# An attention and mixture-of-experts layer: its tail recut and joined, and each token's second returned row added by DMA

**Profile.** The page is one execution under the profiler, slowest core; times in us unless marked ns, Lnnn a source line. Parts: engine busy times, 40 slices in busy tenths (PEclk is TensorE's granted clock), DMA queues, the critical chain, the costliest instruction groups (busy, mean ns, idle before and its releaser), DMA issues. The chain is left out here.

```text
span 2246.1 us, 47392 instructions
## 1 busy us (share of the span) xinstructions
PE 2159.2 (96%) x13613; PEld 1935.4 (86%) x13613; DVE 1636.6 (73%) x4587; ACT 1279.3 (57%) x2779; POOL 859.2 (38%) x1030
## 2 busy tenths in 40 slices
PE   8999999999999999999999999999999999869996
PEld 6899999898888999898898998988899998759985
DVE  5777777778777777778777777777777776655557
ACT  4555555555655555656455556566555555526654
POOL 3333333334335333333244333342363333354454
PEclk9999999999999999999999999999999999789998
DMA  3001000010002100100002000100010000234453
GB/s 107 15 19 37 20 19 19 20 39 20 15 15 68 33 19 19 34 20 20 15 25 68 19 19 20 39 20 15 20 58 19 19 14 15 65 98 123 124 182 110
DMA packets 96596, 92.43 MB, mean 41 GB/s; under 512 B 7592, under 2 KB 87992, under 8 KB 96408
## 3 DMA queue, kind: packets, MB, share of 16 engines
q1 hardware_dynamic: 89928, 72.40, 11.0%
q0 software_dynamic: 6480, 17.77, 2.1%
HBM read 66.07 MB, written 24.07 MB: 40 GB/s over the span
## 5 line engine op out<-in xcount | busy, mean ns | idle before, releaser
L1037 POOL TENSOR_SCALAR probs<-probs,inverse 128x128 f32<-128x128 f32 (+7 forms) x512 | 383.6, 751 | 790.7 <-DVE inverse L961 790.2
L878 ACT ACTIVATE probs<-banks,shift 128x128 f32<-128x128 f32 (+7 forms) x512 | 379.6, 742 | 257.2 <-DVE shift L955 253.1
L884 ACT ACTIVATE probsT_high<-turnP 128x512 fp32r<-128x512 f32 (+2 forms) x640 | 323.3, 532 | 181.5 <-PE turnP L812 169.2
L965 DVE TENSOR_TENSOR probsT_low<-turnP,probsT_high 128x512 fp32r<-128x512 f32 (+2 forms) x640 | 375.5, 604 | 20.6 <-ACT probsT_high L884 14.9
L812 PE MATMUL turnP<-ident,probs 128*128 128x128 f32 x2304 | 339.3, 272 | 0.0
L952 DVE TENSOR_REDUCE row_max<-banks 128x1 f32<-128x128 f32 (+6 forms) x448 | 307.4, 686 | 0.5
L812 PEld LDWEIGHTS turnP<-ident,probs 128*128 128x128 f32 x2304 | 275.8, 140 | 30.1
L731 PE MATMUL unitP<-probsT_high,v_low 128*128 128x512 f32 (+2 forms) x640 | 253.0, 395 | 14.8 <-DVE probsT_low L965 14.1
L802 PE MATMUL banks<-kT_high,qT_high 128*128 128x512 f32 (+2 forms) x768 | 235.7, 361 | 10.0 <-DVE qT_low L931 3.8
L731 PE MATMUL unitP<-probsT_low,v_high 128*128 128x512 f32 (+2 forms) x640 | 230.5, 360 | 0.0
L731 PE MATMUL unitP<-probsT_high,v_high 128*128 128x512 f32 (+2 forms) x640 | 229.9, 359 | 0.0
(11 more groups left out here) (263 smaller groups left out, 5252.0 us busy)
## 6 DMA issues: line engine op xcount, KB each, us to landing
x_stage<-x_disp SPq DMA_DIRECT2D x71, 129.0 KB
raw_wqk<-in_L_attn_w_q SPq DMA_DIRECT2D x66, 128.0 KB, 2.2
raw_wqk<-in_L_attn_w_k SPq DMA_DIRECT2D x66, 128.0 KB, 2.3
raw_wv<-in_L_attn_w_v SPq DMA_DIRECT2D x33, 256.0 KB, 2.9
raw_wo<-in_L_attn_w_o SPq DMA_DIRECT2D x32, 256.0 KB, 2.7
w_routed<-y_rows SPq DMA_DIRECT2D x8, 1024.0 KB, 12.5
x_stage<-in_L_attn_query SPq DMA_DIRECT2D x8, 512.0 KB, 4.5
stream<-in_L_attn_query SPq DMA_DIRECT2D x4, 1024.0 KB, 5.9
```

The source lines that it names most:

```text
L878: act.activation(probs[quad][:, i, 0:keys], slot[:, at0:at0 + keys], ACT.Exp, bias=shift[:, row:row + 1], scale=SCALE, accum_out=row_sum[: ...
L884: act.activation(high, source, ACT.Copy).then_inc(turn_high, 1)
L965: dve.tensor_tensor(low, source, high.bitcast(F32), ALU.subtract).then_inc(turn_low_done, 1)
L1037: pool.tensor_scalar(r, r, inverse[:, row:row + 1], 1.0, ALU.mult, ALU.mult).then_inc(divided, 1)
```

**Starting point.**

- median of three runs: 2244.36 us (2243.7 to 2244.5)
- profiled execution, own time and span: 2247.89 us, 2246.1 us
- TensorE busy in 1700 to 1900 us: 198.8 of 200 us, granted clock 1.00
- TensorE busy in 1900 to 1950, 1950 to 2000, 2000 to 2050 us: 37.4, 40.5, 41.0 us; clock 0.76, 0.93, 0.86
- TensorE busy in 2050 to 2150 us (expert loop): 100.0 of 100 us, clock 1.00
- TensorE and VectorE busy in 2200 to 2246 us: 27.0 and 32.6 us
- GpSimd sums of two returned rows (L1818): 8, mean 3.2 us
- loads of returned rows: 8 of 1024 KB, median 12.5 us from issue to landing

**Task.**

```python
x = query                                  # (4, 1024, 256), 16 heads of 128
q, k, v = x @ w_q + b_q, x @ w_k + b_k, x @ w_v + b_v
w = softmax(causal(q k^T * 128 ** -0.5))   # per head
x = layernorm(x + (w v) @ w_o + b_o)
shared = silu(x @ Ws_gate) * (x @ Ws_up) @ Ws_down          # hidden 352
scores = softmax(x @ W_router)             # 8 experts, the best 2 of each token
y_e = silu(x @ We_gate[e]) * (x @ We_up[e]) @ We_down[e]    # hidden 176
x = layernorm(x + shared + sum over the best 2 of scores[e] * y_e)
```

**Change tried.** The change does six things. The last pass of the attention leaves out the projections for a next pair of heads, turns the first feed-forward tile in their place (`front`) and splits the shared gate and up weights (`shared`). Its tail computes the layer norm's statistics of the last batch. The bias of the output projection is added when a batch's rows arrive, and the routing passes of the earlier batches are four in place of three, with short VectorE steps spread over them. In the feed-forward all routed weights are split by VectorE, pad rows are prepared in DRAM early, and the routing's steps and the chunks stand in another order. The turn of shared tile 4 moves into the end of the expert loop, and the final sums stand earlier among the chunks. The load of returned rows fetches each token's first row alone, and a DMA issued by GpSimd fetches the second and adds it.

```diff
+    if final:
+        unread = [s for s in steps if s["kind"] in ("q", "k") and s["head"] == 2]
+        steps = [dict(s) for s in steps if s not in unread]
...
+            steps.append(dict(kind="front", c=c, bank=s["bank"], banks=1, frees=("tok_low", c + 1), place=s["place"]))
+        steps += [dict(kind="shared", m=m, place=57.25 + 8 * m) for m in range(2)]
...
+    TAIL += [dict(kind="stats", k=s["j"], place=s["place"] + 2.25) for s in TAIL if s["kind"] == "o"]
+    TAIL += [dict(kind="moments", place=len(TAIL) + 2.5)]
...
-                    run(B * PAIRS, TAIL)
+                    run(B * PAIRS - 1, FINAL_STEPS)
+                    run(B * PAIRS, TAIL, route=B - 1)
...
-        CONVERTED = [0, 3, 1, 2, 4, 5, 6]
+        CONVERTED = [0, 3, 1, 2, 6, 5, 4]
...
-                sp.dma_start(x_disp[E * REGION:SLOTS, :].rearrange("(e p) d -> p e d", p=P), pads).then_inc(pads_in, 16)
...
-                    sp.dma_start(x_disp[bass.ds(end, P), :], pads[:, e, :]).then_inc(pads_in, 16)
+                    sp.dma_start(x_disp[bass.ds(end, P), :], rt.pad_rows[e * P:(e + 1) * P, :]).then_inc(pads_in, 16)
...
                 for j in range(TILES):
-                    sp.dma_start(yb[j], rows[:, j * TT:(j + 1) * TT, :]).then_inc(yb_in[j], 16)
+                    sp.dma_start(yb[j][:, :, 0:D], rows[:, j * TT:(j + 1) * TT, 0:D]).then_inc(yb_in[j], 16)
...
# TensorE
-                front("T", 0)
                 chunk(0, 0)
+                front("F", 6)
                 chunk(0, 1)
-                front("F", 6)
-                chunk(0, 2)
                 logits(6)
                 front("F", 7)
+                chunk(0, 2)
+                front("T", 1)
                 logits(7)
-                front("T", 1)
                 chunk(1, 0)
                 chunk(1, 1)
+                rt.rank(pe, LAST, rankB)
...
+                    if i == MOST:
+                        front("T", EARLY)
...
# VectorE
-                weight_low(dve, 0)
-                low("T", 0)
-                for k in range(NB // 2):
-                    rt.add_stats(dve, LAST, k)
-                rt.add_moments(dve, LAST)
...
+                weight_low(dve, 3)
...
                 def final_sum(j):
-                    dve.wait_ge(y_pair, j + 1)
+                    dve.wait_ge(y_whole[j], 16)
                     dve.wait_ge(y_added, j + 1)
...
# GpSimd
-                for k in range(NB // 2):
-                    rt.add_bias(pool, LAST, k)
                 rt.add_rstd(pool, LAST)
...
-                weight_low(pool, 3)
-                weight_low(pool, 1)
-                weight_low(pool, 2)
-                weight_low(pool, 4)
...
-                weight_low(pool, 5)
-                weight_low(pool, 6)
...
                 def pair(j):
                     pool.wait_ge(yb_in[j], 16)
-                    pool.tensor_tensor(yb[j][:, :, 0:D], yb[j][:, :, 0:D], yb[j][:, :, D:2 * D], ALU.add).then_inc(y_pair, 1)
+                    second = y_rows[0:2 * TOKENS, :].rearrange("(b p c) d -> p b (c d)", p=P, c=2)[:, j * TT:(j + 1) * TT, D:2 * D]
+                    pool.dma_start(yb[j][:, :, 0:D], second, accum_op=ALU.add).then_inc(y_whole[j], 16)
```

More of the change, by code:

```diff
@@ L141, in attention_schedule @@
         routing_steps(steps, route)
+    before = steps
+    if final:
+        unread = [s for s in steps if s["kind"] in ("q", "k") and s["head"] == 2]
+        steps = [dict(s) for s in steps if s not in unread]
+        for k, s in enumerate(s for s in steps if "full" in s):
+            s["full"] = k
+        for c, s in enumerate(s for s in unread if s["part"] == 0):
+            steps.append(dict(kind="front", c=c, bank=s["bank"], banks=1, frees=("tok_low", c + 1), place=s["place"]))
+        steps += [dict(kind="shared", m=m, place=57.25 + 8 * m) for m in range(2)]
+        steps.sort(key=lambda s: s["place"])
     last = {}
-    for lap in range(2):
-        for s in steps:
+    for lap, taken in enumerate((before, steps)):
+        for s in taken:
             if "frees" in s:
@@ L179, in routing_steps @@
             insert(at, dict(kind="logit", t=t, bank=bank, banks=1, frees=("a_read", t + 1)))
[L180 to L183, removed]
     if route == 3:
+        for part in range(2):
+            insert(2.5 + 5 * part, dict(kind="shift", part=part))
+        insert(11.5, dict(kind="softmax"))
+        for part in range(15):
+            insert(16.5 + 4 * part, dict(kind="pick", part=part))
+    if route == 4:
         insert(6.5, dict(kind="rank", bank=1, banks=1, frees=("a_placed", 1)))
-        insert(12.5, dict(kind="slots"))
+        for part in range(6):
+            insert(10.5 + 3 * part, dict(kind="place", part=part))
 def engine_order(steps, lag):
@@ L276, in set_consts, with set_pads @@
                            ALU.subtract).then_inc(self.consts_set, 1)
+    def set_pads(self, pool, pads, trash, k):
+        columns = pads[:, :, self.D + 1:self.D + 2]
+        if k == 0:
+            pool.memset(pads, 0.0).then_inc(self.pads_set, 1)
+            pool.wait_ge(self.pads_set, 1)
+        else:
+            pool.wait_ge(self.pads_kept, 16)
+        pool.iota(columns, [[P, self.E], [1, 1]], self.PAD_TARGET + trash * self.E * P, 1,
+                  allow_small_or_imprecise_dtypes=True).then_inc(self.pads_set, 1)
     def add_bias(self, pool, b, k):
@@ L355, in over_experts, with shift_scores @@
         return a[:].unsqueeze(2).to_broadcast([P, self.NB, self.E])
[L357 to L360, removed]
+    def shift_scores(self, dve, b, part):
+        if part == 0:
+            self.wait(dve, "a_read", b, 2)
+            dve.reduce_max(self.best[:], self.score[:], AX.X).then_inc(self.sems["a_link"], 1)
+        else:
+            self.wait(dve, "a_link", b, 8)
+            dve.tensor_tensor(self.score[:], self.score[:], self.over_experts(self.best), ALU.subtract).then_inc(self.sems["a_exp_in"], 1)
     def exps(self, act, b):
@@ L364, in exps, with first_of_equal @@
         act.activation(self.score[:], self.score[:], ACT.Exp).then_inc(self.sems["a_exp_out"], 1)
[L366 to L371, removed]
+    def first_of_equal(self, dve, b, part, dst, values, top):
+        if part == 0:
+            return dve.tensor_tensor(dst[:], values[:], self.over_experts(top), ALU.is_equal)
+        if part == 1:
+            order = self.order[:].unsqueeze(1).to_broadcast([P, self.NB, self.E])
+            return dve.tensor_tensor(dst[:], dst[:], order, ALU.mult)
+        if part == 2:
+            return dve.reduce_max(self.best[:], dst[:], AX.X)
+        return dve.tensor_tensor(dst[:], dst[:], self.over_experts(self.best), ALU.is_equal)
@@ L373, in pick_part @@
     def pick_part(self, dve, b, part):
-        score, first, rest, pick = self.score, self.first_hot, self.rest, self.pick
+        score, first, rest, pick, linked = self.score, self.first_hot, self.rest, self.pick, self.sems["a_link"]
         if part == 0:
             self.wait(dve, "a_exp_out", b, 1)
[L377 to L382, removed]
+            dve.reduce_sum(self.total[:], score[:], AX.X).then_inc(linked, 1)
+            return
@@ L383, in pick_part @@
+        self.wait(dve, "a_link", b, 8 + part)
+        if part == 1:
+            dve.reciprocal(self.total[:], self.total[:]).then_inc(linked, 1)
         elif part == 2:
-            self.link(dve, b, 17, dve.scalar_tensor_tensor(rest[:], first[:], -4.0, score[:], ALU.mult, ALU.add))
-            self.link(dve, b, 18, dve.reduce_max(self.top2[:], rest[:], AX.X))
+            dve.tensor_tensor(score[:], score[:], self.over_experts(self.total), ALU.mult).then_inc(linked, 1)
         elif part == 3:
-            self.first_of_equal(dve, b, 19, pick, rest, self.top2)
+            dve.reduce_max(self.top1[:], score[:], AX.X).then_inc(linked, 1)
+        elif part < 8:
+            self.first_of_equal(dve, b, part - 4, first, score, self.top1).then_inc(linked, 1)
+        elif part == 8:
+            dve.scalar_tensor_tensor(rest[:], first[:], -4.0, score[:], ALU.mult, ALU.add).then_inc(linked, 1)
+        elif part == 9:
+            dve.reduce_max(self.top2[:], rest[:], AX.X).then_inc(linked, 1)
+        elif part < 14:
+            self.first_of_equal(dve, b, part - 10, pick, rest, self.top2).then_inc(linked, 1)
+        else:
@@ L404, in place_run, with place_part @@
                           self.run[:].unsqueeze(1).to_broadcast([P, NB + 1, E]), ALU.add).then_inc(self.sems["a_placed"], 1)
[L405 to L413, removed]
+    def place_part(self, dve, b, part):
+        linked = self.sems["a_link"]
+        if part == 0:
+            self.wait(dve, "a_placed", b, 1)
+            dve.tensor_copy(self.run[:], self.posn[:, self.NB, :]).then_inc(linked, 1)
+            return
+        self.wait(dve, "a_link", b, 22 + part)
+        if part == 1:
+            dve.tensor_tensor(self.prod[:], self.first_hot[:], self.posn[:, 0:self.NB, :], ALU.mult).then_inc(linked, 1)
+        elif part == 2:
```

(138 more changed lines are left out.)

191 lines of the change are left out of this document (104 added, 87 removed).

**Estimate beforehand.** TensorE was taken as never idle until about 1890 us, then waiting at the feed-forward boundary and for GpSimd's scatters before the expert loop; VectorE bounds the tail. Sum: 2244.4 - 40 - 3 - 2 = 2199 us, range 2180 to 2222.

**Outcome.** Faster: a run takes 1.4% less time than it did.

The changed kernel takes 2213.52 us (median of four runs, 2212.82 to 2215.85) against 2244.35 us, 30.8 us less; the ratio is 0.986, 95% interval 0.9845 to 0.9876. So it is 1.2 to 1.6% faster, which is clear of the noise but under 2%. The profiled execution took 2213.11 us, its span is 2211.4 us. The profiled execution of before was 3.5 us slower than its median, so a comparison of the two traces shows 34.7 us of span instead.

The account below looks back on a forecast made before the run.

Parts of the forecast that it names:

- faster: The whole kernel's time falls, given a chance of 0.95, against 0.02 for same and 0.03 for slower.
- Up to about 1890 us TensorE is never idle: In the attention, TensorE was claimed to have no idle time until about 1890 us; no gain was put there.
- The four projections that nobody reads: In the attention, removing 24 matmuls 0.23 us apart was to save TensorE about 5.5 us.
- the boundary between attention and feed-forward: Before the matmul at 1913.21 us, most of TensorE's 6.9 us idle was to go, less a barrier.
- a barrier: At the boundary between attention and feed-forward, about 3 us was to be taken off the idle time saved.
- The start of the expert loop: The first expert matmul was to come at 1970 us, 40 us earlier, 8 us after the last scatter.
- The mechanism: Before the expert loop, pads and six weight splits leave GpSimd; slots at about 1940, scatters at 1940 to 1962 us.
- the turn of tile 4: Behind the expert loop, this turn was to be hidden, a gain of 3 us.
- 2 for which no step is given: The last subtraction in the forecast's sum, 2 us, with no step named for it.
- one lost to the accumulate: Behind the expert loop, the accumulate replacing the GpSimd sum was given no gain and a microsecond of loss.
- the long chain: Behind the expert loop, VectorE was taken as the long chain, with the replaced GpSimd sum off it.
- The accumulating DMA's packets: In the tail, 4096 packets at 0.115 us were to take 29 us of all engines, within 76 us.

**Why the prediction was right in its total and wrong in its parts.**

The forecast was 2199 us and a range of 2180 to 2222; 2213.5 us was measured. The sign and the range held, partly by luck: two large terms that were not in the sum have opposite signs, about 20 us won in the attention and 17 us lost behind the expert loop. The gain was forecast at 45 us and is 30.8, which is 1.4%; where less than 2% counts as the same, this outcome had been given a chance of 0.02 and "faster" 0.95.

**The main cause: VectorE's and GpSimd's queues were relieved of routing work at the places where TensorE waited for them.** Two runs show it. With only the six weight splits put back on GpSimd ahead of the scatters of the last batch's rows, the kernel takes 2233.8 us, 20.3 more; TensorE again waits 12.0 us for dispatched rows (9.8 before the change), and 19.1 of the 23.9 us won between the first shared matmul and the expert loop are lost again. With only the choice of experts put back at its old, crowded places of the attention pass, it takes 2227.5 us, 14.0 more.

**"Up to about 1890 us TensorE is never idle" was wrong, and the largest miss.** It was read from nearly full busy shares. From 200 us to the 125th of 128 attention units TensorE's waits add to about 21 us before and 10 after, most of them for VectorE's low parts of probabilities and queries in the passes that carry a batch's routing. The granted clock fell too: before, from 1.00 to 0.50 (2.4 to 1.2 GHz) for 3.4 us each near 646, 1120, 1571 and 1598 us; after, once, near 1556 us (twice in the traces of four more kernels with the same attention). Three of the four falls before began 0.5 to 1.5 us after a wait of 2.04 or 2.05 us for the probabilities' low part, as here (TensorE's timeline of the kernel before; then the clock, the column before the last two, in windows of 1 us):

```profile
644.51 0.45 PE L731 MATMUL unitP<-probsT_high,v_low 128*128 128x384 f32 x1 [2.04 <-DVE probsT_low L965]
...
646.93 0.63 PE L731 MATMUL banks<-xT_low,wqk_high 128*128 128x512 f32 x1
647.36 0.63 PE L731 MATMUL banks<-xT_high,wqk_low 128*128 128x512 f32 x1
...
650.56 0.40 PE L731 MATMUL banks<-xT_high,wqk_high 128*128 128x512 f32 x1
650.79 0.39 PE L731 MATMUL banks<-xT_low,wqk_high 128*128 128x512 f32 x1
```

```profile
645.00:646.00 1.00, 1.00 (x5) 0.92 0.00 0
646.00:647.00 1.00, 1.00 (x4) 0.50 0.00 0
```

Matmuls of this form start 0.43 us apart at the low level and 0.23 at the high one, so 3.4 us at the low level cost about 1.6 us, an estimate from these rows. Waits and clock together then make some 16 of the 20.6 us by which the attention reached its last pass sooner; the rest is left open. Of these 20.6 us, 14.0 come back when the choice of experts goes to its old places in the second half of the pass; four bunches spread over a whole pass cost 2.4 us, which the intervals do not tell from nothing. So it is where in the pass the steps stand, not that they stand in bunches. What made the other 6 us (the bias added elsewhere, the logits now in another pass than the choice, or in part the spread of 2 to 3 us between traces of the same attention) was not tried apart.

**The four projections that nobody reads and the boundary between attention and feed-forward** were put at 5.5 us and about 4 (6.9 us of idle less 3 for a barrier, a figure that the rows named for it do not show); together the trace shows 5.5. What each is worth was not tried apart. Without the projections TensorE waits 1.9 and 1.65 us for a head's low part (`headT_low`) in the last two passes and 2.95 us at the boundary, where it had waited 6.9.

**The start of the expert loop** was put at 1970 us, 40 us earlier; it came at 1960.4, 50 earlier. Of that, 26.1 us were already in hand at the first shared matmul and 23.9 us were won between there and the loop. The mechanism was the one forecast: slots known at 1919 and scatters at 1920 to 1946 (forecast 1940 to 1962), with GpSimd waiting for the slots where it had still been splitting weights. The loop did not gain the full advance of the scatters, since TensorE's shared chunks now end last, at 1958.5 us.

**Behind the loop a gain was forecast; 15 us were lost.** The forecast's sum takes off 5 us there: 3 for the turn of tile 4 and 2 for which no step is given, while its text expects one lost to the accumulate. The turn of tile 4 was hidden as forecast (2.1 us less from the loop's first matmul to tile 4), and 17.3 us were lost after it. The prediction treated VectorE's sums as the long chain and passed over ScalarE's new order, which is in the diff: `final_norm(1)` to `final_norm(5)` moved up to stand directly behind the moments that they need. The next chunk's silu stood behind a normalisation that waited for VectorE and GpSimd (one normalisation starts at 2150.68 us after 5.17 us of idle, its silu at 2152.66), and TensorE behind the silu: 13.9 us in four waits, 0.6 before. TensorE's granted clock, 1.00 in this stretch before as long as matmuls ran, also falls to 0.50 five times while tiles 4 to 7 run, for 3.4 to 6.8 us, once with the normalisations put back. The whole stretch grew by 17.3 us. With the normalisations alone put back, the kernel takes 2198.6 us, 14.9 less, and the stretch is 77.4 us against 76.4 before. This is the step that put the forecast too low.

**The accumulating DMA's packets were sized nearly rightly (0.115 us forecast, 0.102 measured), and it is off the path but for the first tile.** VectorE waits 4.3 us once, for the first accumulated tile, whose request was issued at 2124.4 us and which was complete at 2135.0, among 4 MB of plain loads; TensorE then waits 3.4 us for VectorE, 3.6 with the normalisations put back. The other seven tiles are there when wanted. The part of the change that gave it its name is worth little: a GpSimd sum in its place costs 1.6 us in the changed kernel (the intervals overlap) and 5.0 us once the normalisations are in their old places. The trace shows only a small part of why: one VectorE sum there is stretched from 1.22 to 2.28 us beside a GpSimd sum, and one GpSimd sum from 2.4 to 4.0 us beside a VectorE sum. The Trainium skill, page "SBUF — State Buffer", section "Who interferes with whom", says that a VectorE instruction with two SBUF inputs contends with a GpSimd instruction that reads SBUF, which this agrees with. The same section says that DMA never contends with a compute engine. The trace agrees: two VectorE sums that ran while accumulating packets took 97 and 99% of the 16 DMA engines needed 1.22 and 1.21 us, as the others did.

**What to carry to other kernels.**

In each engine's queue the operations ran in the order written, so an operation that waits for another engine belongs at least one step behind what it waits for, and work that TensorE needs next goes ahead of it. A busy share of 98% over hundreds of microseconds can hide 20 us of short waits and falls of the clock, so ask for TensorE's waits over the whole program before calling a stretch full. When a diff reorders several queues, price each queue's order apart from the headline operation; here the headline was worth at most 5 us and one list of calls on ScalarE 15.

**What the runs showed of the hardware.**

- An accumulating DMA packet of 1 KB from DRAM into SBUF took 0.102 us of a DMA engine, against 0.050 us for the mean plain packet of 1 KB, loads and stores together, in the same stretch (28.6% of 16 engines in 92 us over 8448 packets); GpSimd needed about 1.3 us to issue one transfer of 512 such rows.
- A VectorE copy of 128x8 numbers took 4.46 us in the kernel before, where a GpSimd split of 4.59 us had begun at 1965.41 us, 0.16 us ahead of it; the same copy with GpSimd's split gone took 0.17 us. It is seen the other way too: GpSimd's power of 128x4 numbers took 1.94 us beside a VectorE sum with two SBUF inputs and 1.02 us without one.
- A split of 128x1408 numbers took 3.2 us on GpSimd and 1.62 us on VectorE, so the move to VectorE halved the work as well as freeing the queue.
